# When may the next group of gathers begin? Two waits of a deformable-attention sampler exchanged for one

## The chip, the cores and the metric

The kernel runs on one core of a Trainium2 chip. A core has five engines with queues of their own: PE (TensorE, matmuls), DVE (VectorE), ACT (ScalarE), POOL (GpSimd) and SP (SyncE, which here only issues transfers). They meet through semaphores; a transfer adds 16 to its semaphore when it has landed. The metric is device time in microseconds (us), from the program's start to its end, the median of several runs.

## The reference, cut to what matters

Two layers on an image of 2 x 64 x 64 pixels and 256 channels. The first is a deformable attention: each pixel has 8 groups (G) of 32 channels, and each group attends to 9 sampled places (K), which are not on the grid of pixels, so that four neighbours are blended:

```python
for g in range(G):
    off = <offsets computed from q> + base[g]            # 9 places for each pixel
    k_list.append(_flow_warp(k_map[:, sl], off) * mask)  # four neighbours of each place, blended
    v_list.append(_flow_warp(v_map[:, sl], off) * mask)
attn = softmax(einsum('bgpc,bgpkc->bgpk', q * scale, k))
out = einsum('bgpk,bgpkc->bgpc', attn, v)                # then a projection, added to x
```

Then come an attention over all 4096 pixels of an image (8 heads of 32, with width-3 convolutions as projections) and a layer of 8 experts of which each pixel takes one.

## The kernel before, in words

The image is cut into B x TILES = 64 tiles of 128 pixels, one pixel to a partition. Before a tile can be sampled, a table in HBM holds, for each pixel and group, one row with the keys and values of its four neighbours (4 x 2 x 32 floats), and a record holds the row number of each of the 72 samples of each pixel.

The class `Sampling` does the rest. Its queues run beside the other work of the same engines, inside one block:

- POOL does nothing else. `pool` goes through the tiles, and for each through the 8 groups; `gather(n, g)` issues 9 indirect DMAs, one for each sampled place, each of which fetches a table row for all 128 pixels into `slot[g]`. There are 8 slots, one for each group, and the next tile uses them again. Ahead of the nine stand waits: for the tile's records (`tile_in`, first group only), for the values of the same slot one tile earlier (`values_made`, line 722), and for landings of the group before (line 725).
- DVE multiplies the keys of a group by the query (`q_times_k`, line 769), sums them (`scores`, line 775), makes logits and weights after four groups, and multiplies the values (`values`, line 821), which sets the slot free by `values_made`.
- PE sums the values (line 878), ACT does the exponentials and copies, and SP loads the records of the tile after next (line 681).

For DVE, PE, ACT and SP a tile is 30 pieces, and the pieces are put by hand between the steps of the other stages: the convolutions and tables for the second image (`stage_maps_ahead`, `stage_tables_ahead`, names with n_ and t_), the projections (p_) and the first seven blocks of the attention over pixels (a_). Each engine's order is fixed when the program is written. So when a gather is late, DVE stands at line 769 with all that is behind it in its queue. When the last tile is sampled, the block ends with one more projection; the last attention block, the mixing and routing and the experts follow and use no gathers of this kind.

Two semaphores count the landings of a group: `gathered[g]` for the first seven gathers (EARLY = 7) and `gathered_late[g]` for the last two. POOL waits at line 725 for the seven of the group before; DVE waits for both.

Of the kernel before, what the change touches and what calls it, by code (L numbers as in the profile page):

```python
# [18 lines left out]
G, K, HC = 8, 9, C // 8  # L19
# [21 lines left out]
E, F, CAP = 8, 4 * C, 5 * B * N // (4 * 8)  # L41
ROUND = float(2 ** 23)
HALF = 15
EARLY = 7
REC = 5 * SAMPLES
LOWEST = -3.0e38

# [1 line left out]
class Tally:  # L49


    def __init__(self, engine, sem, base=0):
        self.engine, self.sem, self.base, self.n = engine, sem, base, 0
# [567 lines left out]
class Sampling:  # L621
# [6 lines left out]
    def __init__(self, nc, stack, d, s, keep):  # L628
        r = Room(nc, stack, "sa")
        self.nc, self.d, self.s, self.keep = nc, d, s, keep  # L630
        self.rec = [r.sb(f"rec{i}", [P, REC]) for i in range(2)]
        self.q = [r.sb(f"q{i}", [P, C]) for i in range(2)]
        self.x = [r.sb(f"x{i}", [P, C]) for i in range(2)]
        self.slot = [r.sb(f"slot{g}", [P, K, 4, 2, HC]) for g in range(G)]
        self.vals = r.sb("vals", [P, 4 * K, P])
        self.proj_w = r.sb("proj_w", [P, CH, C])
        self.proj_b = r.sb("proj_b", [P, C])
        self.outT = r.sb("outT", [P, CH, P])
        self.dots = [r.sb(f"dots{i}", [P, 4, K, 4]) for i in range(2)]
        self.corner = [r.sb(f"corner{i}", [P, 4 * K, 2, 2]) for i in range(2)]  # L640
        self.logit = [r.sb(f"logit{i}", [P, 4, K]) for i in range(2)]
        self.top = [r.sb(f"top{i}", [P, 4]) for i in range(2)]
        self.prob = [r.sb(f"prob{i}", [P, 4, K]) for i in range(2)]
        self.total = [r.sb(f"total{i}", [P, 4]) for i in range(2)]
        self.share = [r.sb(f"share{i}", [P, 4]) for i in range(2)]
        ps = r.ps("sums", [P, 512])
        self.ps_sum = [ps[:, i * P:(i + 1) * P] for i in range(2)]
        self.ps_proj = ps[:, C:2 * C]
        self.const_in = r.sem("const_in")
        self.gathered = [r.sem(f"gathered{g}") for g in range(G)]  # L650
        self.gathered_late = [r.sem(f"gathered_late{g}") for g in range(G)]
        self.values_made = r.sem("values_made")
        self.values_summed = r.sem("values_summed")
        self.logits_made = r.sem("logits_made")
        self.probs_made = r.sem("probs_made")
        self.outT_made = r.sem("outT_made")
        self.projected = r.sem("projected")
        self.biased = r.sem("biased")
        self.x1_made = r.sem("x1_made")
        self.x1_out = [r.sem(f"x1_out{i}") for i in range(2)]  # L660
        self.chain = r.sem("chain")
        self.tile_in = [r.sem(f"tile_in{i}") for i in range(2)]
        self.x_in = [r.sem(f"x_in{i}") for i in range(2)]
        self.links = 0
        self.done = {"SP": 0, "PE": 0, "ACT": 0, "DVE": 0}
# [52 lines left out]
    def gather(self, pool, n, g):  # L718
        if g == 0:
            pool.wait_ge(self.tile_in[n % 2], 32 * (n // 2) + 32)  # L720
        if n > 0:
            pool.wait_ge(self.values_made, G * (n - 1) + g + 1)
        if G * n + g > 0:
            before = G * n + g - 1
            pool.wait_ge(self.gathered[before % G], 16 * EARLY * (before // G + 1))
        for k in range(K):
            pool.indirect_dma_start(  # L727
                out=self.slot[g][:, k, :, :, :].rearrange("p c a n -> p (c a n)"), out_offset=None,
                in_=self.s["table"][n // TILES].rearrange("t p (g n) -> (t p g) n", g=G),
                in_offset=bass.IndirectOffsetOnAxis(ap=self.rec[n % 2][:, g * K + k:g * K + k + 1].bitcast(U32), axis=0),  # L730
            ).then_inc(self.gathered[g] if k < EARLY else self.gathered_late[g], 16)

    def pool(self, pool, flow, tables_met):
        for n in range(B * TILES):
# [27 lines left out]

    def q_times_k(self, dve, t, n, g):

        dve.wait_ge(self.gathered[g], 16 * EARLY * (n + 1))
        dve.wait_ge(self.gathered_late[g], 16 * (K - EARLY) * (n + 1))
        k = self.slot[g][:, :, :, 0, :].rearrange("p k c n -> p (k c) n")
        q = self.q[n % 2][:, g * HC:(g + 1) * HC].unsqueeze(1).to_broadcast([P, 4 * K, HC])
        t.inc(dve.tensor_tensor(k, k, q, ALU.mult))  # L769
# [2042 lines left out]
```

## Time and profile before

| | |
|---|---|
| median of 3 runs | 9637.84 us (9623.13 to 9639.5) |
| profiled execution | 9641.53 us, span 9639.8 us |
| first and last gather of the sampling issued at | 524.0 and 7107.2 us |
| gathers | 4608, median 947 ns, mean 1042 ns on POOL |
| TensorE's granted clock, mean | 0.896 of full speed |

The span runs from the first to the last instruction of the profiled execution; the time of a run is measured around it. POOL is busy in slices 3 to 30 of 40 and nearly idle after them; PE is busy from end to end. A gather counts as busy on POOL while its transfers are being issued, not until they land.

### The profile page before, as it was taken

The numbers are of one execution on the slowest core, as the hardware profiler recorded it, in microseconds if no ns is written. First come the engines' busy times: TensorE is split into PE (matmuls) and PEld (weight loads), VectorE is DVE, ScalarE is ACT, GpSimd is POOL, SyncE is SP. The second block draws the span as 40 slices with busy tenths as digits, with TensorE's granted clock in tenths as the row PEclk, the third lists the DMA queues.
The fourth block names the chain that finished last, engine by engine and source line by source line (L and its number), as shares of the span: only waits on it lengthen the run. The fifth ranks groups of instructions, "written<-read, shape, count | busy, mean of one in ns | idle before, by whom it ended". The sixth has DMA issues, their size and how long they took to land. (4 is left out here: it accounts for less than half of the span.)

```text
span 9639.8 us, 96652 instructions
## 1 busy us (share of the span) xinstructions
PE 7719.4 (80%) x31522; PEld 4161.5 (43%) x31522; DVE 5175.9 (54%) x10029; ACT 3769.4 (39%) x5495; POOL 5060.7 (52%) x4864
## 2 busy tenths in 40 slices
PE   7637767635894798879999877997999799989699
PEld 3623333433442344434444433443444344435466
DVE  6543335555664566656666555665653466634233
ACT  2101103201462266525666533662666155541232
POOL 1067777667777777777777777776730000001322
PEclk9868888867897799979999988997999799999899
DMA  3844335666543545454444355445430311115221
GB/s 129 290 151 137 121 123 178 218 216 208 161 141 110 176 139 146 126 180 126 144 136 144 117 178 181 143 130 172 141 102 25 93 47 46 40 49 154 81 73 54
DMA packets 658546, 1283.59 MB, mean 133 GB/s; under 512 B 189043, under 2 KB 398218, under 8 KB 643408
## 3 DMA queue, kind: packets, MB, share of 16 engines
q0 software_dynamic: 234240, 639.57, 21.2%
q1 hardware_dynamic: 405392, 562.58, 19.4%
q10 hardware_dynamic: 18432, 75.51, 2.0%
q8 instruction: 243, 3.98, 0.2%
q14 instruction: 239, 1.96, 0.1%
HBM read 1003.44 MB, written 278.91 MB: 133 GB/s over the span
## 5 line engine op out<-in xcount | busy, mean ns | idle before, releaser
L727 POOL DMA_INDIRECT sa_slot<-s_table,sa_rec x4608 | 4803.2, 1042 | 2270.9 <-issue 1382.5
L1704 DVE CUSTOM_DVE_ANT_0 a_above<-a_late,a_above 128x512 f32<-128x512 f32 x1600 | 1101.7, 689 | 1441.0 <-PE a_late L1556 1327.6
L1636 ACT ACTIVATE a_p<-a_s 128x1024 f32<-128x1024 f32 x1600 | 1628.1, 1020 | 127.1 <-PE a_s L1594 125.3
L1611 PE MATMUL a_ctx<-a_p,a_v 128*64 128x512 f32 x6400 | 1574.2, 613 | 84.6 <-issue 84.2
L1645 ACT ACTIVATE a_above<-a_diff 128x512 f32<-128x512 f32 x1600 | 957.7, 599 | 1648.7 <-PE a_diff L1544 1380.1
L769 DVE TENSOR_TENSOR sa_slot<-sa_slot,sa_q 128x1152 f32<-128x1152 f32 x512 | 693.9, 1355 | 990.0 <-DMA sa_slot<-s_table,sa_rec 973.7
L1594 PE MATMUL a_s<-a_q,a_k 98*128 98x512 f32 x3200 | 1047.3, 411 | 3.3 <-ACT a_p L1636 3.3
L878 PE MATMUL sa_sums<-keep_ident,sa_vals 128*128 128x128 f32 x4608 | 678.7, 296 | 413.7 <-DVE sa_vals L821 413.7
L1556 PE MATMUL a_late<-a_k,a_q 96*128 96x512 f32 x1600 | 815.5, 510 | 170.0 <-DVE a_pair_max L1704 168.5
L1544 PE MATMUL a_diff<-a_kd,a_q 96*128 96x512 f32 x1600 | 725.6, 453 | 197.0 <-DMA a_q<-s_q 160.4
L878 PEld LDWEIGHTS sa_sums<-keep_ident,sa_vals 128*128 128x128 f32 x4608 | 607.3, 155 | 511.8 <-DVE sa_vals L821 432.3
L2211 POOL MEMSET x_ctx<- 128x2 f32 x2 | 0.2, 106 | 1528.7 <-POOLq L77 1528.7
L1556 PEld LDWEIGHTS a_late<-a_k,a_q 96*128 96x128 f32 x1600 | 318.6, 199 | 1047.0 <-issue 630.8
L1611 PEld LDWEIGHTS a_ctx<-a_p,a_v 128*64 128x64 f32 x6400 | 402.8, 137 | 828.9 <-issue 694.1
L2032 DVE TENSOR_REDUCE a_chunk_max<-a_max 128x1 f32<-128x512 f32 x896 | 552.8, 681 | 309.4 <-PE a_max L1908 309.4
L775 DVE TENSOR_REDUCE sa_dots<-sa_slot 128x36 f32<-128x1152 f32 x512 | 690.8, 1349 | 11.5 <-ACT p_vT L1253 4.6
L821 DVE TENSOR_TENSOR sa_vals<-sa_slot,sa_corner 128x1152 f32<-128x1152 f32 x512 | 681.6, 1355 | 1.8
L1594 PEld LDWEIGHTS a_s<-a_q,a_k 98*128 98x128 f32 x3200 | 584.5, 192 | 130.8 <-ACT a_p L1636 31.4
L1983 ACT ACTIVATE a_p<-a_s 128x1024 f32<-128x1024 f32 x448 | 455.4, 1025 | 450.7 <-PE a_s L1941 445.8
L1210 PE MATMUL p_c<-p_hT,p_w 128*128 128x512 f32 x1152 | 523.1, 613 | 7.1 <-DMA p_wb<-in_bqkv 6.2
L1544 PEld LDWEIGHTS a_diff<-a_kd,a_q 96*128 96x128 f32 x1600 | 322.2, 201 | 311.6 <-DMA a_q<-s_q 162.8
L1908 PE MATMUL a_max<-a_k,a_q 96*128 96x512 f32 x896 | 378.7, 476 | 64.5 <-DVE a_chunk_max L2032 40.2
(280 smaller groups left out, 8080.4 us busy)
## 6 DMA issues: line engine op xcount, KB each, us to landing
sa_slot<-s_table,sa_rec POOLq DMA_INDIRECT x4608, 3.0
s_table<-t_rows ACTq DMA_DIRECT2D x64, 1024.0 KB, 7.5
a_q<-s_q SPq DMA_DIRECT2D x480, 128.0 KB, 3.5
s_part<-a_o SPq DMA_DIRECT2D x160, 256.0 KB, 2.4
t_qwin<-s_dwq SPq DMA_DIRECT2D x64, 512.0 KB, 6.7
t_kvwin<-s_dwkv SPq DMA_DIRECT2D x64, 386.0 KB, 10.4
a_kd<-s_kd SPq DMA_DIRECT2D x384, 64.0 KB, 3.3
a_o<-s_part SPq DMA_DIRECT2D x96, 256.0 KB, 3.4
```

The costliest lines, as they stand in the source:

```text
L727: pool.indirect_dma_start(out=self.slot[g][:, k, :, :, :].rearrange("p c a n -> p (c a n)"), out_offset=None, in_=self.s["table"][n // TIL ...
L769: t.inc(dve.tensor_tensor(k, k, q, ALU.mult))
L775: t.inc(dve.tensor_reduce(self.dots[g // 4][:, g % 4, :, :].rearrange("p k c -> p (k c)"), k, AX_X, ALU.add))
L821: dve.tensor_tensor(self.vals[:, :, j * HC:(j + 1) * HC], v, w.to_broadcast([P, 4 * K, HC]), ALU.mult)\
L878: mm = pe.matmul(self.ps_sum[i], self.vals[:, j, :], self.keep.ident[:, :], start=(j == 0), stop=(j == 4 * K - 1), is_transpose=True)
L1544: pe.matmul(self.ps_diff, self.q[run.n % self.QR][0:3 * HD, t * P:(t + 1) * P], self.kd_tile(run.head, g)[:, :], start=True, stop=True).th ...
L1556: pe.matmul(self.ps_late, self.q[run.n % self.QR][0:3 * HD, t * P:(t + 1) * P], self.k[run.head % self.KR][0:3 * HD, at:at + CHUNK], start ...
L1594: mm = pe.matmul(self.ps_s[slot % 2][:, i * CHUNK:(i + 1) * CHUNK], self.k[run.head % self.KR][:, kb * P:(kb + 1) * P], self.q[run.n % sel ...
L1611: mm = pe.matmul(self.ps_ctx[i * 2 * HD:(i + 1) * 2 * HD, :], self.v_and_ones(run.head, kb), self.p[slot % P_SLOTS][:, i * CHUNK:(i + 1) * ...
L1636: act.activation(self.p[slot % P_SLOTS][:, :], self.ps_s[slot % 2], ACT.Exp, scale=float(HD) ** -0.5).then_inc(self.exped, 1)
L1645: act.activation(self.above[slot % n][:, :], self.ps_diff, ACT.Relu).then_inc(self.diff_got, 1)
L1704: dve.tensor_tensor_reduce(above, self.ps_late, above, 1.0, LOWEST, ALU.add, ALU.max, self.pair_max[:, t, j:j + 1]).then_inc(self.late_got, 1)
```

## The change: what it does

A group of gathers now begins when all nine gathers of the group two ahead of it have landed, in place of the first seven of the group just before. With that one semaphore for each group is enough, and DVE waits once.

```diff
-EARLY = 7
...
-        self.gathered_late = [r.sem(f"gathered_late{g}") for g in range(G)]
...
-        if G * n + g > 0:
-            before = G * n + g - 1
-            pool.wait_ge(self.gathered[before % G], 16 * EARLY * (before // G + 1))
+        if G * n + g > 1:
+            before = G * n + g - 2
+            pool.wait_ge(self.gathered[before % G], 16 * K * (before // G + 1))
         for k in range(K):
             pool.indirect_dma_start(
                 ...
-            ).then_inc(self.gathered[g] if k < EARLY else self.gathered_late[g], 16)
+            ).then_inc(self.gathered[g], 16)
...
-        dve.wait_ge(self.gathered[g], 16 * EARLY * (n + 1))
-        dve.wait_ge(self.gathered_late[g], 16 * (K - EARLY) * (n + 1))
+        dve.wait_ge(self.gathered[g], 16 * K * (n + 1))
```

## Rows read from the trace of the kernel before

**Rows 1.** The page: busy us, share of the span, instructions of each engine.

```profile
PE 7719.4 (80%) x31522; PEld 4161.5 (43%) x31522; DVE 5175.9 (54%) x10029; ACT 3769.4 (39%) x5495; POOL 5060.7 (52%) x4864
```

**Rows 2.** Table by stretch: length, busy of each engine, PE clock, DMA share, GB/s.

```profile
1720.00:2377.00 657.00, 322.87 (x1938) 267.54 (x1935) 357.86 (x635) 93.34 (x180) 450.11 (x433) 0.73 0.66 221
...
4215.00:5246.00 1031.00, 927.77 (x3897) 466.33 (x3896) 658.52 (x1362) 576.00 (x822) 749.98 (x721) 0.94 0.48 144
...
7140.00:9640.00 2500.00, 2225.30 (x8535) 1185.95 (x8535) 1078.90 (x2464) 981.82 (x1342) 224.38 (x228) 0.94 0.22 66
```

**Rows 3.** Gathers on POOL: whole sampling, then its seven stretches: count | busy, mean | idle before.

```profile
L727 POOL DMA_INDIRECT sa_slot<-s_table,sa_rec x4608 | 4803.2, 1042 | 2270.9 <-issue 1382.5 <-DMA sa_q<-s_qpix 490.0 <-DMA sa_slot<-s_table,sa_rec 355.5
...
L727 POOL DMA_INDIRECT sa_slot<-s_table,sa_rec x865 | 878.8, 1016 | 807.7 <-DMA sa_q<-s_qpix 490.0 <-issue 261.4 <-DMA sa_slot<-s_table,sa_rec 51.2
...
L727 POOL DMA_INDIRECT sa_slot<-s_table,sa_rec x433 | 451.5, 1043 | 207.2 <-issue 131.0 <-DMA sa_slot<-s_table,sa_rec 59.3 <-DVE sa_vals L821 16.9
...
L727 POOL DMA_INDIRECT sa_slot<-s_table,sa_rec x576 | 602.9, 1047 | 205.3 <-issue 172.0 <-DMA sa_slot<-s_table,sa_rec 31.0 <-DVE sa_vals L821 2.4
...
L727 POOL DMA_INDIRECT sa_slot<-s_table,sa_rec x720 | 758.4, 1053 | 271.4 <-issue 219.1 <-DMA sa_slot<-s_table,sa_rec 47.2 <-DVE sa_vals L821 5.1
...
L727 POOL DMA_INDIRECT sa_slot<-s_table,sa_rec x721 | 751.5, 1042 | 281.3 <-issue 216.9 <-DMA sa_slot<-s_table,sa_rec 53.6 <-DVE sa_vals L821 10.8
...
L727 POOL DMA_INDIRECT sa_slot<-s_table,sa_rec x288 | 305.2, 1060 | 106.4 <-issue 85.4 <-DMA sa_slot<-s_table,sa_rec 20.5 <-DVE sa_vals L821 0.6
...
L727 POOL DMA_INDIRECT sa_slot<-s_table,sa_rec x1008 | 1058.4, 1050 | 393.8 <-issue 297.5 <-DMA sa_slot<-s_table,sa_rec 94.2 <-DVE sa_vals L821 2.0
```

**Rows 4.** Timeline of POOL: start, length, instruction [idle before, releaser].

```profile
1790.70 0.95 POOL L727 DMA_INDIRECT sa_slot<-s_table,sa_rec  x1 [0.30 <-issue]
1795.75 0.94 POOL L727 DMA_INDIRECT sa_slot<-s_table,sa_rec  x1 [4.11 <-DMA sa_slot<-s_table,sa_rec]
...
1802.01 0.95 POOL L727 DMA_INDIRECT sa_slot<-s_table,sa_rec  x1 [0.31 <-issue]
```

**Rows 5.** Waits of DVE by stretch, in order (4215 to 5246: none): us, times, longest.

```profile
DVE sa_slot L769 <- DMA sa_slot<-s_table,sa_rec: 534.0, 73, 11.2
...
DVE sa_slot L769 <- DMA sa_slot<-s_table,sa_rec: 200.2, 28, 11.6
...
DVE sa_slot L769 <- DMA sa_slot<-s_table,sa_rec: 116.3, 24, 9.1
...
DVE sa_slot L769 <- DMA sa_slot<-s_table,sa_rec: 58.4, 12, 9.1
...
DVE sa_slot L769 <- DMA sa_slot<-s_table,sa_rec: 53.1, 9, 10.0
...
DVE sa_slot L769 <- DMA sa_slot<-s_table,sa_rec: 11.7, 5, 4.0
```

**Rows 6.** The tile `sa_slot`: gathers, from issue to landing.

```profile
DMA to landing us min/median/max: 2.8/3.0/12.0
```

**Rows 7.** DMA queues from 1780 to 1795 us: packets, MB, share of 16 engines.

```profile
DMA packets 1784, 5.14 MB, mean 343 GB/s; under 512 B 378, under 2 KB 1209, under 8 KB 1656
...
q1 hardware_dynamic: 1305, 3.83, 68.5%
q0 software_dynamic: 479, 1.31, 24.9%
```

**Rows 8.** Waits of all engines from 524 to 7140 us: us, times, longest.

```profile
PE sa_sums L878 <- DVE sa_vals L821: 413.7, 30, 41.1
...
PE a_diff L1544 <- DMA a_q<-s_q: 160.4, 7, 30.3
...
DVE p_stats L1326 <- DMA p_x<-s_x: 37.7, 13, 5.4
```

**Rows 9.** Timeline of POOL at the start of the program.

```profile
3.45 8.62 POOL L185 DMA_DIRECT2D s_buf<-w_zeros  x16 [0.32 <-POOL w_zeros L181]
```

**Rows 10.** Timeline of DVE in the stretch of rows 4.

```profile
1801.76 0.32 DVE L536 TENSOR_TENSOR t_off<-t_off,t_bias 128x153 f32<-128x153 f32 x1 [26.53 <-PE t_off L488]
```

## The prediction, written before the change was run

> **What bounds the kernel now.** I read the page first: matmuls are busy 80% of the span and GpSimd (POOL) 52% [rows 1], but those are averages over two halves. The tables by stretch split them. From 524 to about 7140 us the sampling runs beside everything else; after 7140 POOL is nearly idle and PE is busy 2225 of 2500 us [rows 2]. The change touches only the first half, so only that half can move; what follows it starts when it ends and keeps its length.
>
> Inside the first half POOL issues 4608 gathers (64 tiles of 128 pixels, 8 groups, 9 gathers). One takes 1.042 us on average, the step to the next costs a further 0.30 or 0.31 us [rows 3, 4], and 4608 x (1.042 + 0.305) = 6207 us of the 6583 us between the first gather and the last. So POOL issues almost without pause. Whether that matters is told by DVE: before line 769 it stood idle 973.7 us in 151 of 512 groups (the sum of the rows), waiting for a gather to land [rows 5]. Those waits are uneven. Until 3185 us they sum to 850 us (534.0 + 200.2 + 116.3): there POOL sets the pace. From 3185 on they sum to 123 us (58.4, none, 53.1, 11.7): there attention work on PE, ACT and DVE mostly sets it, and POOL is ahead.
>
> **What the old wait costs.** The idle time before L727 beyond the normal step is the stall. I take the idle sum of each stretch, subtract 0.305 us for each gather (between the two values that the timeline prints), and in the first stretch also the 490.0 us before the first gather [rows 3]:
> 524 to 1720: 807.7 - 490.0 - 864 x 0.305 = 54. 1720 to 2377: 207.2 - 132.1 = 75. 2377 to 3185: 205.3 - 175.7 = 30. 3185 to 4215: 271.4 - 219.6 = 52. 4215 to 5246: 281.3 - 219.9 = 61. 5246 to 5656: 106.4 - 87.8 = 19. 5656 to 7140: 393.8 - 307.4 = 86. Together 377 us; the whole stretch gives 2270.9 - 490.0 - 4607 x 0.305 = 376.
>
> The profile puts a small part on `sa_vals`; that wait stands beside the one for landings, and against the landing events of the trace nearly all of it is landings too: in almost every group the step from the ninth issue to the next group is the larger of 0.305 us and the time of the seventh landing plus 0.75 us. One stall is shown [rows 4]: the ninth gather of a group is issued at 1790.70, the next group begins at 1795.75, after 4.11 us idle.
>
> **The change part by part.**
> - *Wait for seven gathers of the group before, removed.* Frees at most the 377 us of POOL time above.
> - *Wait for nine gathers of the group two ahead, added.* Behind it on POOL stand only gathers, and DVE waits for those. A gather lands 3.0 us after its issue at the median, 12.0 at worst [rows 6]. From the last issue of the group two ahead to the first of this one ten steps pass, 10 x 1.25 = 12.5 us; the worst landing plus 0.75 us makes 12.75. So with today's landings it binds in one group of 512, by 0.25 us: I take nothing. Should landings grow by 5 us everywhere, it would bind in bursts, and that is in the high end.
> - *One semaphore a group; DVE waits once instead of twice.* The second wait is an instruction of DVE's sequencer, which ran while the operation before was busy: where the data were there the gap to line 769 is the usual one with or without it. Nothing, and at most some 0.1 us in each of the 151 waits (15 us), less than the ceiling below leaves open.
> - *More gathers in flight.* The rule allows 18 instead of 11 (nine and two). With landings as traced, 12.0 us at worst and one issue each 1.25 us, about 10 are out whatever the rule; more come only if landings grow. Would POOL then be held up in the issuing itself? The 16 zero fills at the start were issued back to back in 8.62 us [rows 9], 0.54 us each. They are 128 x 1320 floats each, 10.8 MB together, of which 8.62 us at the 343 GB/s of [rows 7] carry 3.0: about 12 were out and none was held. I take nothing; the other bound is rival 2.
>
> **How much of the 377 us reaches the end.** In each stretch the end gains no more than POOL is freed, and no more than DVE waits for gathers. Until 3185 us the stall is the smaller: 54 + 75 + 30 = 159. After it DVE's waits are the smaller: 123. The ceiling is 282 us. The floor of this view counts a freed microsecond only where PE too stood still for the sampling: PE waited 413.7 us for `sa_vals` against DVE's 973.7 [rows 8], so 0.42 x 210 = 88 us.
>
> Between them I replayed the 512 groups in order with the traced values: issue times, landing after the last issue, and DVE's own time between two uses of line 769; only the rule at line 725 was exchanged, and POOL still may not pass the values made eight groups earlier. With the old rule the replay ends 9 us from the trace. With the new one sampling ends 201 us earlier than traced, 210 earlier than its own old rule: 141 until 3185 us (18 less than 159, since around 1776 to 1801 us DVE waits 26.53 us for `t_off`, not for a gather [rows 10], and POOL runs its eight groups ahead), 32 in 3185 to 4215, 28 around 5246 to 5656, 9 later. The 61 us of 4215 to 5246 and most of the last 86 only make POOL early. I take **200 us**: 9641.5 - 200 = 9441.5 for the profiled execution, which lay 3.7 us above the median of the runs, so 9438 against the median.
>
> **Rivals.**
> 1. *The landings are bound by bytes, so gathers issued earlier land no earlier.* The stalls are bursts: from 1780 to 1795 us DMA moved 343 GB/s, of it 3.83 MB on SP's queue and 1.31 MB of gathers [rows 7]. If such stretches stay full, a gather issued early only queues. Then 1720 to 2377 us, with 221 GB/s over the whole stretch [rows 2], gives nothing, and after 3185 nothing: 54 + 30 = 84 us, 9554. Against it: mean traffic in the other stretches is some 145 GB/s, so a queue empties within a few microseconds and POOL keeps its lead. The Trainium skill (DMA: Bandwidth & Descriptors, "Issuing engines are not separate DMA queues") says that transfers from all issuing engines share the same 16 DMA engines and interleave; by that rule alone an earlier issue buys no bandwidth, which is this rival. That the two queues share is seen in the burst above; whether bytes or the wait set the end, no trace here shows yet.
> 2. *POOL is held up in issuing when more than 11 gathers are outstanding,* and the stall moves into DMA_INDIRECT's own time. For it: the old rule never let more than 11 gathers out. Against: the zero fills, and that today's landings keep some 10 out at most. Then nothing changes: 9638.
> 3. *Slower: the deeper queue delays the loads from SP.* Seven more gathers (128 rows of 4 x 2 x 32 floats, 0.131 MB, each) are 0.92 MB, at 343 GB/s 2.7 us for a load that stands behind them. Today 20 waits of the first half are for such loads (7 for a_q, 13 for p_x) [rows 8]: 54 us at most. It decides from 200 / 2.7 = 74 exposed loads on. With 100 of them, 270 - 200 = 70 us slower: 9708. Against it: the queue is as deep as that only in bursts.
>
> **How the numbers follow.** My forecast (a gain of 120 to 282 us) 0.74; rival 1 (20 to 120 us) 0.13; rival 2 (no change) 0.06; rival 3 0.07. Predicted 9438. Range: the low end is the ceiling, 9638 - 282 = 9356, rounded to 9360; the high end is rival 1 with its 84 us, 9554, rounded to 9560; it leaves out rivals 2 and 3 and a bit of the edges. 0.2% (19 us) is about what a measurement of this kernel can tell from no change. Faster 0.87, same 0.06, slower 0.07.
>
> **What would show it.** Right: idle before L727 falls from 2271 to some 1950 to 2050 us (490 + 1405 + 50 to 150 of waits for `sa_vals`, as POOL now runs into the values made eight groups earlier); DMA_INDIRECT stays at about 1.04 us; DVE's wait at line 769 falls from 974 to about 760; the last gather is issued near 6900 instead of 7107 us; after the sampling the length is as before. Wrong: DMA_INDIRECT's mean rises (rival 2: by 377 / 4608 = 0.08 us); the median landing grows beyond 3.0 us by microseconds while DVE's wait stays at 970 (rival 1); PE's wait for a_q, or for t_qwin, grows by 100 us or more (rival 3). It would also be wrong if PE, ACT and DVE had no slack where DVE waits: then the wait at line 769 falls as forecast and others grow by as much.

## The result, and the profile after

The changed kernel takes 9446.34 us (median of 8 runs, 9433.84 to 9456.23) against 9638.59 us of the kernel before (8 runs): a ratio of 0.9799, interval 0.9787 to 0.9811. That is 192 us less, 8 us above the 9438 that was predicted. The profiled execution spans 9444.3 us, 195.5 less than before.

The gathers on POOL, in the grouping of [rows 3] (count | busy, mean | idle before). The line is now 725:

```profile
L725 POOL DMA_INDIRECT sa_slot<-s_table,sa_rec x4608 | 4822.7, 1047 | 2025.6 <-issue 1457.6 <-DMA sa_q<-s_qpix 488.6 <-DVE sa_vals L818 55.2
```

Idle time before a gather fell from 2270.9 to 2025.6 us. Less the wait for the first tile and 4607 steps of 0.305 us, 2025.6 - 488.6 - 1405.1 = 132 us are left of 376. A gather itself costs the same, 1.047 us after 1.042.

Every engine is busy for nearly as long as before [rows 1]; the page after:

```profile
PE 7705.2 (82%) x31522; PEld 4156.2 (44%) x31522; DVE 5172.6 (55%) x10029; ACT 3766.7 (40%) x5495; POOL 5080.7 (54%) x4864
```

So the gain is idle time. TensorE's mean granted clock rose a little, from 0.896 to 0.903 of full speed; with it PE's busy time fell by 14 us (7719.4 to 7705.2), so the clock is at most a small part of the 195 us.

The landings that POOL still waited for, and DVE's waits for PE's `a_late` and for gathers, in the view of [rows 5] (us, times, longest), now over the whole run:

```profile
POOL sa_slot L725 <- DMA sa_slot<-s_table,sa_rec: 24.2, 74, 2.0
```

```profile
DVE a_above L1701 <- PE a_late L1553: 1337.7, 930, 4.9
DVE sa_slot L766 <- DMA sa_slot<-s_table,sa_rec: 675.4, 101, 9.7
```

The row of POOL held 355.5 us in 130 groups before [rows 3]; the 24.2 us in 74 groups are almost only the normal step of 0.3 us each. DVE's wait for gathers fell from 973.7 to 675.4 us. The other row of DVE, in the kernel before:

```profile
DVE a_above L1704 <- PE a_late L1556: 1327.6, 923, 5.3
```

It is 10 us longer now. All waits of DVE between its first and its last multiplication of keys (the lines at the end of this section) together fell from 2733 to 2541 us, by 193. So 298 us less of waiting for gathers are not 298 us of time: some 105 us come back as other waits of DVE, and the end moves by 195. They are spread over many rows; the largest two are 25 us each (`sa_x`, for PE's projection of a finished tile, and `a_o`, for PE's `a_ctx`).

The burst of [rows 4], where POOL stood 4.11 us at a group's end, as the changed kernel passes it (timeline of POOL; the first line is the ninth gather of the same group, the second the first of the next):

```profile
1741.31 0.95 POOL L725 DMA_INDIRECT sa_slot<-s_table,sa_rec  x1 [0.30 <-issue]
1742.56 0.94 POOL L725 DMA_INDIRECT sa_slot<-s_table,sa_rec  x1 [0.30 <-issue]
```

No stall; here the landing events of the trace (the semaphore updates that the transfers leave) put the last landing of the first group at 1744.2 us, after the next group was already being issued.

The first and the last multiplication of keys (tile view; the numbers behind the colon are its length, then the first and last start):

```profile
L766 DVE TENSOR_TENSOR sa_slot<-sa_slot,sa_q x512: 1341/1353/1425, 564.9 to 6913.6; 128x1152 f32<-128x1152 f32 x171
```

In the kernel before the last one began at 7110.7 us:

```profile
L769 DVE TENSOR_TENSOR sa_slot<-sa_slot,sa_q x512: 1342/1354/1429, 564.4 to 7110.7; 128x1152 f32<-128x1152 f32 x171
```

So the whole gain is there at the end of the sampling (197 us of a span that is 195.5 shorter), and what follows is as long as before, within 2 us (9639.8 - 7110.7 = 2529.1, 9444.3 - 6913.6 = 2530.7).

### The profile page after: what moved, and what is told of

It is laid out like the page before. It is cut to its first block and busy times, and to the rows that moved or that the text cites. A ratio compares the mean times of both kernels' runs of the same rounds, so it can differ in the third digit from the quotient of the medians.

```text
span 9444.3 us, 96143 instructions
## 1 busy us (share of the span) xinstructions
PE 7705.2 (82%) x31522; PEld 4156.2 (44%) x31522; DVE 5172.6 (55%) x10029; ACT 3766.7 (40%) x5495; POOL 5080.7 (54%) x4864
## 5 line engine op out<-in xcount | busy, mean ns | idle before, releaser
L725 POOL DMA_INDIRECT sa_slot<-s_table,sa_rec x4608 | 4822.7, 1047 | 2025.6 <-issue 1457.6
L766 DVE TENSOR_TENSOR sa_slot<-sa_slot,sa_q 128x1152 f32<-128x1152 f32 x512 | 693.3, 1354 | 692.0 <-DMA sa_slot<-s_table,sa_rec 675.4
L1541 PE MATMUL a_diff<-a_kd,a_q 96*128 96x512 f32 x1600 | 723.8, 452 | 196.5 <-DMA a_q<-s_q 151.3
```

The costliest lines, as they stand in the source:

```text
L725: pool.indirect_dma_start(out=self.slot[g][:, k, :, :, :].rearrange("p c a n -> p (c a n)"), out_offset=None, in_=self.s["table"][n // TIL ...
L1541: pe.matmul(self.ps_diff, self.q[run.n % self.QR][0:3 * HD, t * P:(t + 1) * P], self.kd_tile(run.head, g)[:, :], start=True, stop=True).th ...
```

## The experiments

Theory A is the prediction's: the gain is POOL's freed stalls, as far as DVE was waiting for gathers. Rival B: landings are bound by bytes, so an earlier issue brings little, or the limit on gathers in flight protects other loads. Rival C: the gain lies in DVE's second wait. Rival D: PE, ACT and DVE had no more slack than was gained. Beside the first four experiments the kernel before took 9652.42 us, beside the last two 9670.12 us.

**The new wait with the two semaphores of before.** Against the changed kernel:

```diff
-            pool.wait_ge(self.gathered[before % G], 16 * K * (before // G + 1))
+            pool.wait_ge(self.gathered[before % G], 16 * EARLY * (before // G + 1))
+            pool.wait_ge(self.gathered_late[before % G], 16 * (K - EARLY) * (before // G + 1))
...
-            ).then_inc(self.gathered[g], 16)
+            ).then_inc(self.gathered[g] if k < EARLY else self.gathered_late[g], 16)
...
-        dve.wait_ge(self.gathered[g], 16 * K * (n + 1))
+        dve.wait_ge(self.gathered[g], 16 * EARLY * (n + 1))
+        dve.wait_ge(self.gathered_late[g], 16 * (K - EARLY) * (n + 1))
```

> The wait for the group two ahead, but the two semaphores of a group are kept: POOL waits for seven and for two landings of that group, DVE waits for both as before. Theory A (the gain is POOL's freed stalls): as fast as the changed kernel, 9446 us within 15. Rival C (the gain, or a part, is DVE's second wait that is gone): between 9638 and 9446; if the wait was worth 0.1 us in each of 512 groups, some 50 us above 9446.

Measured: 9444.69 us, ratio to before 0.9787 (0.9774 to 0.9801). The whole gain is there with both semaphores and DVE's two waits. Rival C falls; one semaphore a group is tidier and worth nothing that can be measured.

**No wait for landings.** The three lines of the wait at line 723 are taken out; POOL waits only for its slot and, at a tile's start, for the records.

> POOL waits for no landings at all, only for its slot to be free. Theory A: the wait for the group two ahead ended last in 2 of 512 groups, for 2 us in sum, so nothing changes: 9446 within 15, and POOL's idle time beyond the step of 0.305 us stays near 133 us. Rival B (landings are bound by bytes, and a limit on the gathers in flight protects the other loads): slower than 9446, with PE's wait for a_q and t_qwin growing.

Measured: 9443.01 us, ratio 0.979 (0.9777 to 0.9804). Waits of POOL (us, times, longest):

```profile
POOL sa_slot L722 <- issue: 1396.2, 4583, 0.3
POOL sa_slot L722 <- DMA sa_q<-s_qpix: 485.6, 1, 485.6
POOL sa_slot L722 <- DVE sa_vals L815: 133.3, 24, 19.3
```

With no landing to wait for, the releasers come out clean: 4583 normal steps of 0.305 us, none longer than 0.3, and 24 waits for slots, 133.3 us, or 126 us beyond the normal steps. These are nearly all of the 132 us that the changed kernel has left: POOL has run eight groups ahead and waits for DVE. The new wait does nothing that can be measured; it costs nothing either. PE's wait for a_q was 160.4 us before [rows 8], 151.3 in the changed kernel and 153.4 here, so neither the old limit nor the new one protects a load, and that half of rival B falls.

**Six landings of the group before, and nine.** Two other sizes of the same stall: the kernel before with EARLY = 6, and the changed kernel with its wait turned back to the group just before:

```diff
-        if G * n + g > 1:
-            before = G * n + g - 2
+        if G * n + g > 0:
+            before = G * n + g - 1
```

> The kernel before, with six instead of seven landings of the group before. Theory A: the replay of the traced groups with this rule frees POOL of 150 us of its 377 and ends 138 us earlier than before, so near 9500 us (9470 to 9540). Rival B: an earlier issue in a burst lands no earlier, so at most the 84 us of the stretches without bursts, 9555 or more.

> The changed kernel with its wait for nine landings, but of the group just before. Theory A: each group now stalls POOL for the landing of the ninth gather (2.06 us at the median after its issue) and 0.75 us, less the normal step of 0.305: 2.5 us and more in 512 groups. The replay gives 1656 us of stalls in place of 377, and an end 1280 us later than before, some 10900 us. Rival: if the landing wait cost only where DMA is in a burst, the stalls would stay at some hundred us and the time below 10000.

Measured: 9533.8 us with six, ratio 0.9884 (0.9868 to 0.9899), and 10886.16 us with nine, ratio 1.1279 (1.1262 to 1.1296). Gathers on POOL, with six:

```profile
L727 POOL DMA_INDIRECT sa_slot<-s_table,sa_rec x4608 | 4826.6, 1047 | 2119.8 <-issue 1395.9 <-DMA sa_q<-s_qpix 489.0 <-DMA sa_slot<-s_table,sa_rec 224.1
```

and with nine:

```profile
L725 POOL DMA_INDIRECT sa_slot<-s_table,sa_rec x4608 | 4785.7, 1039 | 3520.7 <-DMA sa_slot<-s_table,sa_rec 1685.0 <-issue 1258.7 <-DMA sa_q<-s_qpix 493.0
```

The stalls are 2119.8 - 489.0 - 1405.1 = 226 us with six and 3520.7 - 493.0 - 1405.1 = 1623 us with nine, and 376 with seven. The replay gave 377 - 150 = 227 and 1656. The times: 119 us below the kernel before of the same chip for 138 forecast (rival B allowed 84), 1234 above it for 1280. One mechanism explains stalls from 226 to 1623 us, in size too. With seven, the kernel before stood at the edge of a cliff: by the landing events the seventh landing comes 0.48 us before the ninth issue ends at the median, so a group stalls only when its landings come late (193 of 511 by more than 0.15 us); with nine all 511 stall.

**Half the bytes.** From the second tile on a gather fetches 128 floats a row; the samples are not those of the reference.

```diff
-                out=self.slot[g][:, k, :, :, :].rearrange("p c a n -> p (c a n)"), out_offset=None,
-                in_=self.s["table"][n // TILES].rearrange("t p (g n) -> (t p g) n", g=G),
+                out=self.slot[g][:, k, :, :, :].rearrange("p c a n -> p (c a n)")[:, 0:(8 if n == 0 else 4) * HC], out_offset=None,
+                in_=self.s["table"][n // TILES].rearrange("t p (g n) -> (t p g) n", g=G if n == 0 else 2 * G),
```

> The changed kernel, but from the second tile on each gather fetches rows of 128 floats in place of 256 (half of the neighbours; from other rows of the table), so the samples are not those of the reference. As many gathers, half their bytes. Theory A: POOL's issuing sets the pace, its number of instructions is the same, so 9446 within 25 us. Rival B (bytes): DVE's wait at the multiplication of keys falls by well over 100 us and the time to 9350 or less.

Measured: 9378.74 us, ratio 0.9701 (0.9685 to 0.9717): neither expectation. Against the changed kernel it is 65 us by the two profiled spans and 94 us by the ratios (0.0098 of 9638.59); the two kernels ran on different chips. The waits over the sampling:

```profile
DVE sa_slot L766 <- DMA sa_slot<-s_table,sa_rec: 668.4, 108, 9.7
...
PE a_diff L1541 <- DMA a_q<-s_q: 138.5, 7, 26.4
```

DVE's wait for gathers did not move (675.4 to 668.4), which speaks against rival B as I had put it: with half the bytes the gathers are as late as before for DVE. What shrank lies elsewhere: POOL's issuing by 23 us (4822.7 to 4799.7), and waits for other loads, of a_q by 12.8 and of p_wb, p_x and t_kvwin together by 23. These lie on different engines, so they do not add up to a cause, and no run here separates them. By DVE's first multiplication of a tile, 36 us are there when the 27th tile begins (at 3037.0 in place of 3073.5 us) and 67 at the last one; so some 30 us come in a stretch where DVE of the changed kernel waited 7.6 us for gathers. So bytes have a part in the time, some 65 us or more, but not by way of the wait that the change removes; by which way stays open.

**Six gathers in place of nine.** From the second tile on; the other three places keep the first tile's samples.

```diff
-        for k in range(K):
+        for k in range(K if n == 0 else FEW):
...
-            pool.wait_ge(self.gathered[before % G], 16 * K * (before // G + 1))
+            pool.wait_ge(self.gathered[before % G], 16 * K + 16 * FEW * (before // G))
...
-        dve.wait_ge(self.gathered[g], 16 * K * (n + 1))
+        dve.wait_ge(self.gathered[g], 16 * K + 16 * FEW * n)
```

> The changed kernel, but from the second tile on each group issues six of its nine gathers (the other three places keep the first tile's samples). POOL's work falls from 4608 x 1.35 = 6220 to about 4190 us. Theory A: POOL no longer sets the pace anywhere, DVE's remaining 675 us of waits nearly vanish; the change turned 298 us less of DVE's wait into 195 us, so 0.65 of some 620 us: near 9040. Rival D (PE, ACT and DVE had no more slack than the 200 us, and the rest of DVE's waits is free): 9300 or more.

Measured: 9043.05 us, ratio 0.9359 (0.9343 to 0.9375). Waits of POOL and DVE:

```profile
POOL sa_slot L726 <- DVE sa_vals L819: 969.1, 63, 42.4
...
DVE sa_slot L767 <- DMA sa_slot<-s_table,sa_rec: 95.2, 21, 9.2
```

POOL now waits 969 us for DVE where DVE waited for POOL. The remaining waits of DVE were mostly time: 580 us fewer go with 403 us between the medians (424 by the ratios to the kernel before, as the two kernels ran on different chips). Rival D falls. A third of the bytes went with the gathers, and the run does not separate the two: two thirds of what half the bytes were worth is an estimate of 43 to 63 us, so most of the 400 us is POOL's issuing, not all. That the forecast of 9040 us is met to 3 us is in part luck: it took no account of the bytes, nor of a chip on which the kernel before took 32 us longer. When the 27th tile begins, 391 of the 404 us at the last multiplication of keys are there (2682.2 after 3073.5 us). So for the first part of the sampling the run says what bounds the changed kernel: POOL's issuing of gathers at 1.047 + 0.305 us each.

## Why the prediction was right, point by point

- **POOL sets the pace until 3185 us, the attention mostly after it.** Shown: 135 of the 197 us are there at that tile, which is the 27th, and of what six gathers gain over the changed kernel 391 of 404 us. What the changed kernel has left of DVE's wait for gathers, until the 27th tile begins at 3073.5 us and after it:

```profile
DVE sa_slot L766 <- DMA sa_slot<-s_table,sa_rec: 667.8, 100, 9.7
...
DVE sa_slot L766 <- DMA sa_slot<-s_table,sa_rec: 7.6, 1, 7.6
```

- **376 us of stalls, nearly all for landings.** Shown: by the landing events 192 of the 193 groups that stalled, with 366 of the 376 us, were released last by a landing; and with the landing wait gone only 126 us of waits for slots are left.
- **The ceiling of 282 us.** Here a sum does not follow its own rule. The rule takes the smaller of stall and wait in each stretch, but for the second half the sum took all of DVE's 123 us. Stretch by stretch the smaller are 52, 0, 19 and 12 us, together 83, and the ceiling would be 242. Nor is that a strict bound: at the tiles next to 5246 and 5656 us the sampling gained 28 us, as the replay had it, where POOL had stalled for 19; the replay lets POOL carry a lead from one stretch into the next. The low end of the range hung on the 282; the measured gain lies below both.
- **200 us of them reach the end.** Measured 197 at the last multiplication of keys, and 192 between the medians. By stretch DVE's first use of a tile moved, by the traces: 135 us at the tile that began at 3185 us before (141 forecast), 33 more by 4215 (32), 23 more by 5656 (28), 6 more to the end (9).
- **The new wait binds in one group, by 0.25 us.** By the landing events it held one group back, by 1.7 us beyond the normal step. Landings stayed as they were: 2.08 us after the last issue ended at the median (2.07 before), 12.5 us at most (11.0).
- **One semaphore: nothing.** Shown by the first experiment, within the intervals of the two ratios, some 12 us either way each. The 0.1 us for a second wait of DVE, from which the bound of 15 us is made, is shown by no run.
- **What would show it.** Idle before the gathers 2026 us, in 1950 to 2050; last gather issued at 6881 (6900 forecast); DMA_INDIRECT 1.047 us (1.04). The one figure off is DVE's wait: 675 in place of 760. The replay held DVE's own time between two uses of line 769 fixed; in the run DVE waited some 105 us longer in there for other engines. That the end was met all the same is explained, not shown: as long as POOL sets the pace, what DVE waits elsewhere comes off its wait for the next gather.
- **Rival 1** allowed no gain in the bursty stretch from 1720 to 2377 us. DVE's first use of the tiles at its ends (timelines of DVE), before:

```profile
1749.30 1.35 DVE L769 TENSOR_TENSOR sa_slot<-sa_slot,sa_q 128x1152 f32<-128x1152 f32 x1
...
2399.01 1.35 DVE L769 TENSOR_TENSOR sa_slot<-sa_slot,sa_q 128x1152 f32<-128x1152 f32 x1
```

and after:

```profile
1717.13 1.35 DVE L766 TENSOR_TENSOR sa_slot<-sa_slot,sa_q 128x1152 f32<-128x1152 f32 x1
...
2292.20 1.35 DVE L766 TENSOR_TENSOR sa_slot<-sa_slot,sa_q 128x1152 f32<-128x1152 f32 x1
```

649.7 us became 575.1: 75 us, what POOL was freed of there. So the rule of the Trainium skill (DMA: Bandwidth & Descriptors, "Issuing engines are not separate DMA queues"), that transfers of all issuing engines share the same DMA engines, is no argument against an earlier issue here. No run here tests the rule itself. A likely reason, which no run shows by itself: a gather that is already issued lands when the burst lets it, while one that POOL has yet to issue then costs another 1.25 us of POOL.
- **Rival 2** (POOL held up in issuing) would have shown 0.08 us more a gather; it is 0.005. (That 12 zero fills were out at the start was worked out from the rate of another stretch. In those 8.62 us POOL's queue moved 1.14 MB, not 3.0, so some 14 were out; the argument holds.) **Rival 3** (other loads late) would have shown at a_q and t_qwin: 151.3 us after 160.4, and 20.9 after 25.5.

No version ran faster than the changed kernel with all its work: two semaphores and no wait at all are the same within their intervals.

## What to carry to other kernels

An engine that only issues transfers is a bound like any other when its issue time fills the stretch (4608 x 1.35 us of 6583 here); a wait on its queue then costs nearly its whole length where that engine sets the pace (135 of 159 us until 3185 us), even if it is seldom, and little where it does not (62 of 218 us after that). A throttle should look far enough back that it only ever looks at what has long landed. The smaller of the stall and the consumer's wait in a stretch gives a rough ceiling, and a replay of the traced groups under the new rule gave the number, for rules that gave from 9446 to 10886 us. A consumer's wait that falls is not all time; here 298 us less of it went with 195 us at the end, and 580 us less with some 400. When two profiles are compared, the stretches must hold the same work: what ended at 7140 us before ends some 200 us earlier after.

## What was not expected of the hardware

Half the bytes in each gather shortened the kernel by 65 us or more without making the gathers less late for DVE. Their landing came earlier by the landing events (1.69 us after the last issue ended at the median, in place of 2.08), and POOL's issuing took 1.042 in place of 1.047 us. A landing that POOL waits for costs more than its lateness: by the landing events, in the 192 stalls of the kernel before that a landing ended, the next group began 0.76 us after it at the median (0.26 to 1.07), against a step of 0.305 us with no wait.
